# Eight-core decoder kernel: the halves of q and k of the narrow attentions, stacked by DMA through DRAM

## The chip, the cores and the metric

The kernel runs on the 8 cores of one Trainium2 chip, each core on its own eighth of the batch (8 of 64 sequences), with no traffic between cores. Each core has TensorE (PE in the profile), VectorE (DVE), ScalarE (ACT), GpSimd (POOL) and SyncE (SP). SP computes nothing here: it issues all DMAs, in program order, and waits for semaphores between them. The metric is device time in microseconds of the slowest core. A smaller time is better.

## The reference

Two decoder layers run over `x` of 64 sequences x 128 tokens x 128 channels. Each sub-layer has a layer norm ahead of it and adds its result to `x`. Layer 0 is a causal self-attention with 16 heads of width 8, a cross-attention with 16 heads of width 64 over 77 context tokens, and a mixture of 8 experts with the two best weighted. Layer 1 is a self-attention with 16 heads of width 8 and a relative position bias, a cross-attention with 16 heads of width 8 over the 77 context tokens with a mask, and a feed-forward of 16 gated columns.

The three attentions of head width 8 are the "narrow" ones: `self0`, `self1` and `cross1`. Cut to what matters, each computes this, for every sequence:

```python
xn = layernorm(x)
q, k, v = xn @ Wq + bq, src @ Wk + bk, src @ Wv + bv       # src: xn, or the context in cross1
for h in range(16):                                         # head width 8
    s = q[:, h] @ k[:, h].T * scale + mask_or_bias          # 128 x 128 (128 x 77 in cross1)
    out[:, h] = softmax(s) @ v[:, h]
x = x + out @ Wo + bo
```

## The kernel before

Each core has 8 sequences, handled as 4 pairs. A pair of one sub-layer goes through a front (norm, projection of q, k and v), a middle (scores, softmax) and a back (weighted values, output projection). The program is written by steps: in a step the front of one pair, the middle of the pair before it and the back of the one before that stand together, cut in four quarters (`r` = 0 to 3). `NarrowChain` writes this order for PE, ACT, DVE and SP by hand, and each engine runs its own list in order. The chain has 4 pairs for `self0`, and 8 in a row for `self1` and then `cross1`; the wide cross-attention and the experts stand between them. Steps of neighbouring sub-layers overlap at the ends.

**Precision.** Products run in a rounded float32 form (fp32r). To keep the accuracy, q and k are each split in a high half `hi` (the rounded value) and a low half `lo` (the rest). ACT writes `hi` (`round_qk`, lines 545 and 546), DVE writes `lo` (`low_halves`, lines 613 and 616). Both lie as channel x token. One matmul with a contraction of 128 rows then gives the scores of 4 heads at a time: 4 heads x 8 channels x 4 copies, where q is stacked as (hi, lo, hi, lo) and k as (hi, hi, lo, lo). A set of 4 heads is a "group", and a head's place in it a "quad"; `k_wide` is a block-diagonal matrix with one block of 32 rows for each quad and zeros elsewhere.

**How the stack is made before.** `stack` (lines 422 to 430) multiplies `hi` and `lo` by selection matrices `sel`, 8 matmuls for k in quarter 1 and 8 for q in quarter 2. ACT copies the results out of PSUM (`copy_k`, line 572, and `copy_q`, line 553). SP then spreads k from `k_stack` to the four diagonal blocks of `k_wide`, on-chip memory to on-chip memory, with four DMAs of 32 partitions each (`spread_keys`, line 376). The scores of that pair (line 464) are the first work of the next step on PE. Behind them in the same quarter PE has the next pair's projection of q and k (lines 406 and 412), from which ACT makes the next `hi`.

**Queues.** SP is one queue. Beside the spreading it issues the loads of weights and of the context. Of the other DMAs, the ones of 65 rows (`columns_bc_wide` 65 x 512 and one `columns_wg` 65 x 16) are spoken of below. The DMAs issued between 219.5 and 234.2 us have these rows, each row one packet: `columns_rows` 16, `columns_bc_wide` 65, `columns_wg` 128 and 65, `columns_bg` 64, `columns_wc` and `columns_wp` 128 each, `columns_bp`, `columns_gain` and `columns_shift` 128 each, `bias_lines` 16. Between 189 and 194 us they are `self_w`, `self_cols`, `self_bo_wide`, `self_flip`, `cross_w`, `cross_cols`, `cross_bo_wide`, `cross_mask_raw` with 128 rows each, and `self_table` and `self_onehot` with 32 each. (The 1 MB load of `self_natural` is issued in the first of these stretches too, at 233.96 us, but its packets come behind 234.2 us.)

## Time and profile before

| What | Value |
|---|---|
| Runs | 451.18, 451.88, 455.81 us; median 451.88 us |
| Profiled execution | span 451.8 us on the slowest core, core 5; no other time is given for it |
| Spans of the cores | 446.5, 446.8, 446.7, 446.7 us on cores 0 to 3; 446.1, 451.8, 451.8, 447.2 us on cores 4 to 7 |
| Busy share of the slowest core | PE 91%, PE weight loads 77%, DVE 75%, ACT 52%, POOL 29% |
| DMA | 24,234 packets, 16.33 MB, mean 36 GB/s; the hardware queue's packets fill 14.3% of 16 engines' span |
| Chain that ended last | PE 72%, DVE 13%, ACT 7%, issue 6% |

The span runs from the first to the last instruction of the core. Busy time of PE counts pipelined matmuls, so a matmul "takes" 0.28 us in a row where the next one starts 0.12 us later; what a group of them costs is read from start to start. DMAs are issued on SP (SPq rows) and their packets run on 16 DMA engines. A transfer's landing time runs from its issue to its completion.

### The profile page before, as it was taken

How to read it: one execution, taken by the hardware profiler on the slowest of the kernel's cores; microseconds unless marked ns; L12 is line 12 of the kernel's file. 1: busy time of each engine (PE TensorE's matmuls, PEld its weight loads, DVE VectorE, ACT ScalarE, POOL GpSimd, SP SyncE). 2: the span in 40 equal slices, each digit the busy share in tenths (PEclk: the TensorE clock that was granted, in tenths of full speed). 3: DMA queues.
4: the chain of work that ended last, by engine and by line, in shares of the span. 5: the costliest groups of instructions: out<-in, count | busy, mean ns of one | idle time of the engine just before them, and what ended most of it. 6: DMA issues, size and time to landing. Idle time of an engine off the chain costs nothing.

```text
span 451.8 us, 9631 instructions; the slowest of 8 cores (446.1 to 451.8 us)
## 1 busy us (share of the span) xinstructions
PE 409.3 (91%) x3601; PEld 347.9 (77%) x3601; DVE 337.7 (75%) x885; ACT 235.5 (52%) x357; POOL 131.5 (29%) x192
## 2 busy tenths in 40 slices
PE   1689998989999998889999999999999999988984
PEld 0557786768798987779999999778888888775664
DVE  7479778969786876854776885888888777684875
ACT  1248884462635555452223334477776877875332
POOL 5501081012323364210376542510110111213432
PEclk9999999999999999989999999999999999997599
DMA  6501320000440000020321002022021101100001
GB/s 163 161 19 36 56 55 1 1 8 1 127 162 1 2 1 0 26 46 1 64 73 41 1 1 47 2 49 55 14 43 37 38 8 24 30 1 2 1 13 35
DMA packets 24234, 16.33 MB, mean 36 GB/s; under 512 B 8955, under 2 KB 22587, under 8 KB 23804
## 3 DMA queue, kind: packets, MB, share of 16 engines
q1 hardware_dynamic: 24188, 15.72, 14.3%
q8 instruction: 29, 0.48, 0.4%
q14 instruction: 17, 0.14, 0.1%
HBM read 9.70 MB, written 0.54 MB: 23 GB/s over the span
## 4 chain that ended last, share of the span: by engine, by line
PE 72%; DVE 13%; ACT 7%; issue 6%; POOL 0%; POOLq 0%; DVEq 0%; ACTq 0%
PE banks L474 9%; PE banks L1337 6%; PE banks L489 5%; PE banks L1322 3%; PE banks L464 3%; PE banks L1324 3%; PE banks L1323 3%; PE banks L1051 3%; PE banks L1015 3%; PE banks L426 3%; PE banks L428 2%; PE banks L1040 2%; PE banks L1026 2%; PE banks L497 2%; PE banks L1746 2%
## 5 line engine op out<-in xcount | busy, mean ns | idle before, releaser
L128 POOL TENSOR_TENSOR var_eps<-moments,eps_col 128x2 f32<-128x2 f32 x24 | 4.7, 196 | 166.2 <-DVE moments L123 166.2
L1382 ACT ACTIVATE moe_gate<-banks 128x512 f32<-128x512 f32 x32 | 19.1, 597 | 55.6 <-PE banks L1324 55.5
L587 DVE TENSOR_REDUCE narrow_b_row_max<-banks 128x4 f32<-128x512 f32 (+1 forms) x64 | 36.1, 581 | 12.8 <-PE banks L464 12.5
L1448 DVE TENSOR_TENSOR moe_hidden<-moe_gate,banks 128x512 f32<-128x512 f32 x32 | 21.9, 686 | 24.4 <-ACT moe_gate L1382 24.1
L533 ACT COPY narrow_b_probsT<-banks 128x1024 f32<-128x1024 f32 (+1 forms) x32 | 32.3, 1009 | 14.9 <-PE banks L474 14.9
L941 POOL TENSOR_TENSOR cross_probs<-cross_exps,cross_inv_sums 128x616 f32<-128x616 f32 x16 | 19.5, 1219 | 58.9 <-DVE cross_inv_sums L1208 58.9
L1337 PE MATMUL banks<-moe_wd,moe_hidden 128*128 128x128 f32 x256 | 34.5, 278 | 1.6 <-DVE moe_weighted L1432 1.1
L474 PE MATMUL banks<-ident,narrow_b_probs 128*128 128x128 f32 (+1 forms) x256 | 34.2, 276 | 1.5 <-ACT narrow_b_probs L526 1.2
L594 DVE TENSOR_TENSOR narrow_b_shifted<-banks,narrow_b_row_max 128x512 f32<-128x512 f32 (+1 forms) x64 | 35.4, 575 | 0.1
L1337 PEld LDWEIGHTS banks<-moe_wd,moe_hidden 128*128 128x128 f32 x256 | 31.2, 191 | 2.7 <-issue 1.9
L474 PEld LDWEIGHTS banks<-ident,narrow_b_probs 128*128 128x128 f32 (+1 forms) x256 | 28.3, 144 | 5.6 <-ACT narrow_b_probs L526 2.9
L587 DVE TENSOR_REDUCE narrow_a_row_max<-banks 128x4 f32<-128x512 f32 x32 | 21.0, 686 | 13.4 <-PE banks L464 13.2
L1107 ACT ACTIVATE cross_exps<-cross_shifted 128x616 f32<-128x616 f32 x16 | 11.5, 717 | 34.0 <-DVE cross_shifted L1175 34.0
L526 ACT ACTIVATE narrow_b_probs<-narrow_b_shifted 128x1024 f32<-128x1024 f32 (+1 forms) x32 | 28.7, 897 | 0.2 <-DVE narrow_b_shifted L594 0.2
L464 PE MATMUL banks<-narrow_b_k_wide,narrow_b_q_stack 128*128 128x512 f32 (+1 forms) x64 | 24.4, 402 | 0.0
L1169 DVE TENSOR_REDUCE cross_row_max<-banks 128x4 f32<-128x308 f32 x32 | 14.8, 475 | 12.0 <-PE banks L1015 11.9
L1120 ACT COPY cross_probsT<-banks 77x1024 f32<-77x1024 f32 x16 | 16.1, 1009 | 13.8 <-PE banks L1026 13.7
L1322 PE MATMUL banks<-moe_xnT_hi,moe_gate_hi 128*128 128x256 f32 x64 | 20.7, 324 | 1.1 <-ACT cross_probsT L1120 1.1
L1015 PE MATMUL banks<-cross_k_wide,cross_q 128*128 128x154 f32 x128 | 21.5, 294 | 0.0
L489 PE MATMUL banks<-narrow_b_probsT,narrow_b_v 128*32 128x128 f32 (+1 forms) x512 | 20.6, 279 | 0.6 <-ACT narrow_b_probsT L533 0.6
L594 DVE TENSOR_TENSOR narrow_a_shifted<-banks,narrow_a_row_max 128x512 f32<-128x512 f32 x32 | 21.0, 681 | 0.0
L533 ACT COPY narrow_a_probsT<-banks 128x1024 f32<-128x1024 f32 x16 | 16.2, 1011 | 8.7 <-PE banks L474 8.7
(301 smaller groups left out, 1270.6 us busy)
## 6 DMA issues: line engine op xcount, KB each, us to landing
narrow_a_k_wide<-narrow_a_k_stack SPq DMA_DIRECT2D x16, 128.0 KB, 2.6
narrow_b_k_wide<-narrow_b_k_stack SPq DMA_DIRECT2D x16, 128.0 KB, 2.6
narrow_b_k_wide<-narrow_b_k_stack SPq DMA_DIRECT2D x16, 78.0 KB, 2.1
moe_gate_raw<-in_moe_gate SPq DMA_DIRECT2D x1, 1024.0 KB, 6.5
moe_up_raw<-in_moe_up SPq DMA_DIRECT2D x1, 1024.0 KB, 10.3
moe_wd<-in_moe_down SPq DMA_DIRECT2D x1, 1024.0 KB, 12.9
self_natural<-bias_lines SPq DMA_DIRECT2D x1, 1024.0 KB, 6.0
x_all<-in_x SPq DMA_DIRECT2D x4, 128.0 KB, 4.4
```

What stands on the lines that cost most here:

```text
L464: pe.matmul(bank, self.buf.q_stack[:, p % 2, g, u * TOK:(u + 1) * TOK], self.buf.k_wide[:, p % 2, g, u, :, 0:self.KP], start=False, stop=T ...
L474: last = pe.transpose(self.banks_probsT[0:self.KL, h * TOK:(h + 1) * TOK], self.buf.probs[:, chunk % 2, h, 0:self.KL], self.core.ident[:, :])
L489: last = pe.matmul(self.bank_pv[32 * j:32 * j + 32, g * TOK:(g + 1) * TOK], self.buf.v[0:self.KL, p % 2, u, QUADS * g + j, :], self.buf.pr ...
L526: act.activation(self.buf.probs[:, chunk % 2, :, 0:self.KL], self.buf.shifted[:, chunk % 2, :, 0:self.KL], ACT.Exp).then_inc(self.s.probs_ ...
L533: act.copy(self.buf.probsT[0:self.KL, chunk % 2, :], self.banks_probsT[0:self.KL, :]).then_inc(self.s.probsT_ready, 1)
L587: dve.tensor_reduce(self.buf.row_max[:, r % 2, heads], self.banks_score[:, heads, 0:self.KL], AX.X, ALU.max).then_inc(self.s.max_ready, 1)
L594: dve.tensor_tensor(self.buf.shifted[:, r % 2, heads, 0:self.KL], self.banks_score[:, heads, 0:self.KL], self.buf.row_max[:, r % 2, heads] ...
L941: pool.tensor_tensor(self.probs[:, r % 2, :, :], self.exps[:, r % 2, :, :], self.inv_sums[:, r % 2, :].unsqueeze(2).to_broadcast([TOK, 8, ...
L1015: last = pe.matmul(self.banks_score[:, 4 * b + 2 * n:4 * b + 2 * n + 2, 0:CTX], self.q[:, par, tile, u * TOK:(u + 1) * TOK], self.k_wide[: ...
L1322: pe.matmul(out, self.w_hi[which][:, tile, :], self.xnT_hi[:, m % 2, :], start=True, stop=False)
L1337: last = pe.matmul(self.bank_down[m % 2][:, at:at + C], self.hidden[:, e % 2, f, u * TOK:(u + 1) * TOK], self.wd[:, e * F_TILES + f, :], s ...
L1448: dve.tensor_tensor(self.hidden[:, e % 2, :, :], self.gate[:, e % 2, :, :], self.bank_up[e % 2].rearrange("p (f t) -> p f t", f=self.F_TILES),
```

## The change

The selection matrices, the 16 selection matmuls of each pair, the two ACT copies and `k_stack` go. `hi` and `lo` become the two parts of one tile `halves`. As soon as `hi` is written, SP stores its k once and its q twice to DRAM, and the same for `lo`; then four loads fetch the stacked k into the diagonal blocks of `k_wide`, and one load fetches the stacked q. The columns of the weights are permuted on the host, so that the heads' channels lie as the DRAM lines need them. The loads of `cross0`'s weights move on SP from the very start to behind the first pair's stacking. Four guards that protected the freed PSUM banks change or go.

The core of the diff:

```diff
-    def spread_keys(self, sync, p):
+    def k_lines(self, parity, part):
+        width = 2 * self.KP
+        return bass.AP(tensor=self.k_rows.tensor, offset=parity * QUADS * 2 * 32 * 256 + part * 32 * width,
+                       ap=[[2 * 32 * width, QUADS], [width, 32], [1, width]])
+
+    def store_half(self, sync, p, part, ready):
 
         n = self.base + p
-        wait_for(sync, self.s.k_copied, n + 1)
+        wait_for(sync, ready, n + 1)
+        wait_for(sync, self.s.q_stack_ready, 16 * (n - 1))
+        wait_for(sync, self.s.k_ready, 16 * QUADS * (n - 1))
+        halves = self.buf.halves[:, p % 2, part, :].bitcast(F32)
+        sync.dma_start(self.k_lines(n % 2, part), halves[:, 256:256 + 2 * self.KP]).then_inc(self.s.k_stored, 16)
+        for copy in range(2):
+            sync.dma_start(self.q_rows[n % 2, :, part, copy], halves[:, 0:256]).then_inc(self.s.q_stored, 16)
+
+    def stack_rows(self, sync, p):
+
+        n, width = self.base + p, 2 * self.KP
+
+        wait_for(sync, self.s.score_psum, (n - 1) * 8)
+        wait_for(sync, self.s.k_stored, 16 * 2 * (n + 1))
         sync.wait_ge(self.s.zeroed[p % 2], self.buffer_set)
-
-        wait_for(sync, self.s.score_psum, (n - 1) * 8)
         for j in range(QUADS):
-            rows = slice(32 * j, 32 * j + 32)
-            sync.dma_start(self.buf.k_wide[rows, p % 2, :, :, j, 0:self.KP].bitcast(F32),
-                           self.buf.k_stack[rows, :, :, 0:self.KP].bitcast(F32)).then_inc(self.s.k_ready, 16)
+            rows = bass.AP(tensor=self.k_rows.tensor, offset=(n % 2) * QUADS * 2 * 32 * 256 + j * 2 * 32 * width,
+                           ap=[[0, 2], [GROUPS * width, 2 * HD], [1, GROUPS * width]])
+            sync.dma_start(self.buf.k_wide[32 * j:32 * j + 32, p % 2, j, 0:GROUPS * width].bitcast(F32),
+                           rows).then_inc(self.s.k_ready, 16)
+        wait_for(sync, self.s.q_stored, 16 * 4 * (n + 1))
+        sync.dma_start(self.buf.q_stack[:, p % 2, :, :].bitcast(F32),
+                       self.q_rows[n % 2].rearrange("j a b (d g) c -> (j a b d) g c", g=GROUPS)).then_inc(
+                           self.s.q_stack_ready, 16)
...
     def scores(self, pe, r, p, b):
         n, u, g = self.base + p, r // 2, 2 * (r % 2) + b
         if r == 0 and b == 0:
-            wait_for(pe, self.s.q_stack_ready, n + 1)
+            wait_for(pe, self.s.q_stack_ready, 16 * (n + 1))
             wait_for(pe, self.s.k_ready, 16 * QUADS * (n + 1))
...
     def round_qk(self, act, p):
         n = self.base + p
         wait_for(act, self.s.qk_psum, n + 1)
-        wait_for(act, self.s.k_stack_psum, n - 1)
...
+        wait_for(act, self.s.q_stored, 16 * 4 * (n - 1))
+        wait_for(act, self.s.k_stored, 16 * 2 * (n - 1))
...
-        if r == 2 and front:
-            front.spread_keys(sync, front_pair)
+        if r == 1 and front:
+            front.store_half(sync, front_pair, 0, front.s.hi_ready)
+            front.store_half(sync, front_pair, 1, front.s.lo_ready)
+            front.stack_rows(sync, front_pair)
...
-                    cross0.setup_sync(sync)
...
+                    if (step, r) == (0, 2):
+                        cross0.setup_sync(sync)
...
-                    if (step, r) == (-1, 0):
-                        core.zero_selectors(dve)
...
-                        core.prepare_vector(dve)
...
+    q_rows = nc.dram_tensor("narrow_q_rows", (2, QUADS, 2, 2, 32, 2 * TOK), F32, kind="Internal").ap()
+    k_rows = nc.dram_tensor("narrow_k_rows", (2, QUADS, 2, 32, 2 * TOK), F32, kind="Internal").ap()
```

On SP, around the first pair of `self1` (tile names with `narrow_b`): before, with the DRAM lines of the bias ahead of it and the context load behind it.

```order
L299 DMA bias_lines<-self_line 16x256
L302 DMA self_natural<-bias_lines 128x16x128
L376 DMA narrow_b_k_wide<-narrow_b_k_stack 32x8x128 x12
L364 DMA narrow_b_ctxT<-in_ctxT 128x2x78
L376 DMA narrow_b_k_wide<-narrow_b_k_stack 32x8x128 x4
```

And in the changed kernel, from the same place, one pair and the start of the next:

```order
L282 DMA bias_lines<-self_line 16x256
L285 DMA self_natural<-bias_lines 128x16x128
L362 DMA narrow_k_rows<-narrow_b_halves 4x32x256
L364 DMA narrow_q_rows<-narrow_b_halves 4x32x256 x2
L362 DMA narrow_k_rows<-narrow_b_halves 4x32x256
L364 DMA narrow_q_rows<-narrow_b_halves 4x32x256 x2
L376 DMA narrow_b_k_wide<-narrow_k_rows 32x1x1024 x4
L379 DMA narrow_b_q_stack<-narrow_q_rows 128x1024
```

Four DMAs for a pair have become eleven. The stores' destination has 4 as its first dimension, and the loads of k have a source that begins with a repeat of 2 (`[0, 2]` in the diff). The loads stand behind the stores on the same queue.

On PE, the first pair of `self0` (tile names with `narrow_a`), from the projection of v to the next pair's transposes: before, the first and the last two of the 16 selection matmuls.

```order
L419 MATMUL banks<-self_w,narrow_a_xnT 128x128 x2
L426 MATMUL banks<-narrow_a_hi,sel 128x256
L428 MATMUL banks<-narrow_a_lo,sel 128x256
...
L398 MATMUL banks<-ident,narrow_a_xn 128x128 x2
L462 MATMUL banks<-self_mask_bf,ident_bf 128x512
L464 MATMUL banks<-narrow_a_k_wide,narrow_a_q_stack 128x512
```

And in the changed kernel:

```order
L423 MATMUL banks<-self_w,narrow_a_xnT 128x128 x2
L402 MATMUL banks<-ident,narrow_a_xn 128x128 x2
L448 MATMUL banks<-self_mask_bf,ident_bf 128x512
L450 MATMUL banks<-narrow_a_k_wide,narrow_a_q_stack 128x512
L448 MATMUL banks<-self_mask_bf,ident_bf 128x512
L450 MATMUL banks<-narrow_a_k_wide,narrow_a_q_stack 128x512
L410 MATMUL banks<-narrow_a_xnT,self_w 128x256
L416 MATMUL banks<-narrow_a_xnT,self_w 128x256
```

The selection matmuls are gone, and nothing else moves on PE. The scores (line 450 now) still stand ahead of the next pair's projection of q and k (lines 410 and 416), and they are what waits for the stacked q and k.

## Rows read from the trace of the kernel before

**Rows 1.** The page, part 1: busy time and share of PE and DVE.

```profile
PE 409.3 (91%) x3601; PEld 347.9 (77%) x3601; DVE 337.7 (75%) x885; ACT 235.5 (52%) x357; POOL 131.5 (29%) x192
```

**Rows 2.** The page, part 4: the chain that ended last, by engine and line.

```profile
PE 72%; DVE 13%; ACT 7%; issue 6%; POOL 0%; POOLq 0%; DVEq 0%; ACTq 0%
PE banks L474 9%; PE banks L1337 6%; PE banks L489 5%; PE banks L1322 3%; PE banks L464 3%; PE banks L1324 3%; PE banks L1323 3%; PE banks L1051 3%; PE banks L1015 3%; PE banks L426 3%; PE banks L428 2%; PE banks L1040 2%; PE banks L1026 2%; PE banks L497 2%; PE banks L1746 2%
```

**Rows 3.** Windows, one step of self1 and one of cross1; columns in the first line.

```profile
core 5: us, PE busy (x) PEld busy (x) DVE busy (x) ACT busy (x) POOL busy (x), PEclk, DMA share, GB/s
303.40:320.40 17.00, 17.00 (x162) 14.27 (x161) 14.16 (x31) 12.24 (x16) 1.59 (x3) 1.00 0.17 37
353.10:367.20 14.10, 13.47 (x154) 11.50 (x153) 10.22 (x31) 10.53 (x17) 1.51 (x4) 1.00 0.14 30
```

**Rows 4.** Timeline (start us, us, engine, line, operation), first and last of eight k-stack matmuls.

```profile
306.19 0.36 PE L426 MATMUL banks<-narrow_b_hi,sel 128*128 128x256 f32 x1
...
307.10 0.28 PE L428 MATMUL banks<-narrow_b_lo,sel 128*128 128x256 f32 x1
```

**Rows 5.** Timeline: selectors, k's hi of two self0 pairs, first scores of first and last.

```profile
1.24 1.76 DVE L156 MEMSET sel<- 128x2048 f32 x1 [1.24 <-PEq L2322]
...
13.53 0.47 ACT L546 ACTIVATE narrow_a_hi<-banks,self_cols 128x256 fp32r<-128x256 f32 x1
...
23.69 0.98 PE L464 MATMUL banks<-narrow_a_k_wide,narrow_a_q_stack 128*128 128x512 f32 x1
...
27.67 0.47 ACT L546 ACTIVATE narrow_a_hi<-banks,self_cols 128x256 fp32r<-128x256 f32 x1
...
71.64 0.58 PE L464 MATMUL banks<-narrow_a_k_wide,narrow_a_q_stack 128*128 128x512 f32 x1
```

**Rows 6.** Timeline: halves and first scores of pairs in self1 and cross1.

```profile
264.44 0.47 ACT L546 ACTIVATE narrow_b_hi<-banks,self_cols 128x256 fp32r<-128x256 f32 x1
...
286.40 0.39 PE L464 MATMUL banks<-narrow_b_k_wide,narrow_b_q_stack 128*128 128x512 f32 x1
...
302.92 0.47 ACT L546 ACTIVATE narrow_b_hi<-banks,self_cols 128x256 fp32r<-128x256 f32 x1
304.48 0.47 DVE L616 SCALAR_TENSOR_TENSOR narrow_b_lo<-banks,self_cols,narrow_b_hi 128x256 fp32r<-128x256 f32 x1
...
317.59 0.40 PE L464 MATMUL banks<-narrow_b_k_wide,narrow_b_q_stack 128*128 128x512 f32 x1
319.95 0.47 ACT L546 ACTIVATE narrow_b_hi<-banks,self_cols 128x256 fp32r<-128x256 f32 x1
...
334.60 0.40 PE L464 MATMUL banks<-narrow_b_k_wide,narrow_b_q_stack 128*128 128x512 f32 x1
...
392.80 0.41 PE L464 MATMUL banks<-narrow_b_k_wide,narrow_b_q_stack 128*128 128x312 f32 x1
```

**Rows 7.** The page, part 6: DMA issues, KB each, us to landing.

```profile
narrow_b_k_wide<-narrow_b_k_stack SPq DMA_DIRECT2D x16, 128.0 KB, 2.6
self_w<-in_self_w SPq DMA_DIRECT2D x2, 256.0 KB, 2.6
out_dram<-x_all SPq DMA_DIRECT2D x4, 128.0 KB, 1.8
```

**Rows 8.** The tile k_wide: issue time of its DMAs on SP, ns min/median/max.

```profile
L376 SPq DMA_DIRECT2D narrow_b_k_wide<-narrow_b_k_stack x32: 585/596/1536, 273.0 to 388.0; - x32
```

**Rows 9.** Windows: two of large loads, one of a store to DRAM.

```profile
10.00:14.00 4.00, 3.12 (x8) 1.85 (x8) 2.03 (x12) 1.21 (x3) 1.69 (x3) 1.00 0.96 311
128.00:130.00 2.00, 2.00 (x18) 1.86 (x18) 1.73 (x4) 0.00 (x0) 0.00 (x0) 1.00 0.89 350
437.40:438.10 0.70, 0.70 (x8) 0.69 (x7) 0.66 (x4) 0.00 (x0) 0.00 (x0) 1.00 0.50 143
```

**Rows 10.** DMA queues, packets on the hardware queue: 219.5 to 234.2, then 188.9 to 198.

```profile
q1 hardware_dynamic: 1164, 0.92, 28.3%
q1 hardware_dynamic: 1248, 0.77, 40.4%
```

More of the change, by code:

```diff
@@ L232, in __init__ @@
     def __init__(self, core, sems, buf, name, phase, order, dram, scale_q, scale_out, last_front, buffer_set, setup_psum,
-                 context=None, causal=None, mask=None, relative=None, guards=None):
+                 rows, context=None, causal=None, mask=None, relative=None, guards=None):
         self.core, self.s, self.buf, self.phase, self.name = core, sems, buf, phase, name
@@ L241, in __init__ @@
         self.own = context is None
+        self.q_rows, self.k_rows = rows
         self.KL, self.KP = (TOK, TOK) if self.own else (CTX, CTXP)
@@ L420, in project_v, with keys_of @@
         last.then_inc(self.s.v_psum, 1)
-    def stack(self, pe, p, which, first_col, width, psum_sem):
-        for g in range(GROUPS):
-            out = self.banks_stack[:, g, 0:width]
-            pe.matmul(out, self.core.sel[:, 2 * which, g, :], self.buf.hi[:, p % 2, first_col:first_col + width],
-                      start=True, stop=False)
-            last = pe.matmul(out, self.core.sel[:, 2 * which + 1, g, :], self.buf.lo[:, p % 2, first_col:first_col + width],
-                             start=False, stop=True)
-        last.then_inc(psum_sem, 1)
-    def stack_k(self, pe, p):
-        wait_for(pe, self.s.q_stack_ready, self.base + p)
-        if p == 0:
-            pe.wait_ge(self.core.sel_ready, 1)
-            wait_all(pe, self.guards.get("stack", ()))
-        self.stack(pe, p, 1, 256, 2 * self.KP, self.s.k_stack_psum)
-    def stack_q(self, pe, p):
-        wait_for(pe, self.s.k_copied, self.base + p + 1)
-        self.stack(pe, p, 0, 0, 2 * TOK, self.s.q_stack_psum)
+    def keys_of(self, p, g, u):
+        first = (2 * g + u) * self.KP
+        return self.buf.k_wide[:, p % 2, :, first:first + self.KP]
     def scores(self, pe, r, p, b):
@@ L2054, in gpsimd, with decoder_program @@
             pool.tensor_tensor(self.y_rstd[:, :], self.y_var[:, :], core.minus_half[:, :], ALU.pow).then_inc(self.rstd_step, 1)
-def decoder_program(nc, d, lines, out):
+def decoder_program(nc, d, lines, rows, out):
     core = Core(nc)
@@ L2096, in decoder_program @@
     cross1 = NarrowAttention(core, narrow, second_buffers, "cross1", 4, 2, part("cross1"), 1.0, scale, last_front=12,
-                             buffer_set=2, setup_psum=[core.psum[:, 0, C:2 * C]], context=d["ctxT"], mask=d["mask"])
+                             buffer_set=2, setup_psum=[core.psum[:, 0, C:2 * C]], rows=rows,
+                             context=d["ctxT"], mask=d["mask"])
     self1.guards["front"] = [(self1.b_out_ready, 1), (self1.line_ready, 1), (cross1.b_out_ready, 1)]
     columns = GatedColumns(core, "columns", 5, part("columns"), out, core.psum[:, 3, 0:GatedColumns.COLS], {
-        "setup": [(narrow.q_stack_ready, 12)],
-        "front": [(narrow.q_stack_ready, 12)],
+        "setup": [(moe.weighted_ready, 16)],
+        "front": [(moe.weighted_ready, 16)],
         "cols": [(narrow.shifted_ready, 96)],
```

89 lines of the change are left out of this document (28 added, 61 removed).

## The prediction, as it was put on record before the changed kernel ran

> **What bounds the kernel now.** I read the page first. PE is busy 91% of the span, DVE 75% [rows 1], and the chain that ended last is PE for 72% [rows 2]. The selection matmuls (lines 426 and 428) have 3% and 2% of that chain, some 23 us: the most that their removal can give. The windows of one step come next [rows 3]: in self1 PE is busy for all 17.0 us of a step and DVE for 14.2; in cross1 PE for 13.5 of 14.1. So the narrow steps run at PE's pace, with DVE close behind in self1.
>
> The timeline then shows how much time q and k have to reach the next scores. In self1 `hi` is complete at 302.92 + 0.47 = 303.4 us, `lo` at 304.95, and the scores of that pair start at 317.59 [rows 6]: 14.2 us after `hi`. From first scores to the next pair's complete `hi` it is 320.42 - 317.59 = 2.8 us. In self0 the first pair has 14.0 to 23.69, 9.7 us [rows 5]. Call L the time from `hi` to scores that the new path needs. Scores stand ahead of the next projection on PE, so a step can't be shorter than 2.8 + L. The forecast is a question of L.
>
> **What the change removes.** Eight selection matmuls go from 306.19 to the last start at 307.10, plus one spacing: 1.0 us [rows 4]. Two such groups make 1.9 to 2.0 us a pair, somewhat less in cross1. ACT loses two copies; nothing waits for it once the matmuls are gone, so I cost that at nothing. The DVE selectors of the start go too, 1.76 us of memset at 1.24 us [rows 5]; the norm behind it waits for the load of x as well, so between 0 and 1.8 us; I take 0. The changed guards name work that is long done, and the new waits of ACT and DVE are for stores of two pairs before, done as well: nothing.
>
> **What it adds: issue.** One pair has eleven DMAs on SP in place of four. One issue takes 0.6 us on this queue [rows 8], so 6.6 us a pair. SP has nothing else to do in a step but a context load, and its waits hold nobody but those behind it in the queue. Issue alone fits.
>
> **What it adds: transfer.** For a pair of self0 or self1 the stores are 6 x 131 KB = 786 KB, the loads of k 4 x 131 KB = 524 KB, the load of q 524 KB: 1.83 MB, where 0.52 MB moved before. In cross1 the k transfers are 80 KB each. Which engines carry them decides. The two windows of the queue [rows 10] tell something on that. The second has ten DMAs of 8 x 128 + 2 x 32 = 1088 rows, and 1248 packets: 160 more, 16 for each DMA, one end-of-transfer packet for each of 16 engines. In the first the rows add up to 994 and the packets to 1164: 170 more for eleven DMAs. Nine times 16 is 144, and the two DMAs of 65 rows have the other 26, 13 each, the largest divisor of 65 below 16. So a DMA is cut over as many engines, at most 16, as divide its first dimension. No DMA here has two different first dimensions. In the change the stores go from 128 partitions to a destination that begins with 4, and the loads of k from a source that begins with a repeat of 2 to 32 partitions. An engine can only take equal pieces if both sides are cut alike, so I take four engines for a store, two for a load of k, and 16 for the load of q.
>
> The Trainium skill, "DMA: Bandwidth & Descriptors", section "Why a DMA increments its semaphore by 16 and not by 1", says that a DMA runs on the largest number up to 16 that divides the slowest dimension of both sides. By that rule the stores have 4 and the loads of k 2 engines, as I take it; the 13 of this trace agree, and no row shows the mixed case. Without it the first rival below is the sum. The same page, section "Anatomy of one DMA — SWDGE (gpsimd) path", has about 2.0 us plus bytes at 436 GB/s for a transfer on all engines, an estimate of 2.3 us for each of the 131 KB ones; that speaks for that rival, and the landings of 1.8 to 2.6 us [rows 7] agree with it for DMAs on 16 engines.
>
> **The price of an engine.** A busy engine moves 311 / (0.96 x 16) = 20.2, 350 / (0.89 x 16) = 24.6 and, with rows of 512 B to DRAM, 143 / (0.50 x 16) = 17.9 GB/s [rows 9]. I take 22 for the stores with rows of 1 KB and 24.6 for loads with 4 KB; 17.9 is the slow end for both. What lies around a transfer is 1.8 us of landing [rows 7] less 8.2 KB / 17.9 GB/s = 0.5: 1.3 us.
>
> The engines that load k also carry stores, in issue order: 786 KB / 4 = 197 KB at 22 is 8.9 us; 524 / 2 = 262 KB at 24.6 is 10.7; their share of q, 33 KB, is 1.3. With 1.3 around it L = 22.2 us. In cross1: stores (160 + 524) / 4 = 171 KB, 7.8 us; k 160 KB, 6.5; L = 16.9. If loads and stores lay on different engines the k chain alone would be about 20; at 17.9 GB/s throughout L is 28.8.
>
> **The sum,** from the first scores of a pair to those of the next, with 0.1 us for the mask matmul or 0.5 for the bias matmuls ahead of line 464:
> - self0: 14.0 + 22.3 = 36.3 for the first; second 4.4 (28.1 - 23.7, still slow there, [rows 5]) + 22.3 + 1.5 for cross0's 2 MB of weights, now queued behind the first pair's loads: 28.2; two more of 2.8 + 22.3 = 25.1. The fourth pair's scores start at 114.7, not 71.64: +43.
> - self1, first pair: before, 264.9 to 286.4, 21.5 us, hidden in the experts' tail [rows 6]; now 22.7: +1.
> - Three steps from 286.40 to 334.60 took 48.2; now 3 x 25.5 = 76.5: +28.
> - Four steps to 392.80 took 58.2; now 4 x (2.8 + 17.0) = 79.2: +21.
>
> That is +93. The 2 us of PE a step are no gain, since PE then waits some 10 us a step. With such idle time PE may also run its front part slowly, as at the start, where scores took 0.98 us for 0.58 later and scores to `hi` 4.4 for 2.8 [rows 5]: 0 to 1.6 us a step. Slow throughout, 15 us of PE work would be 30 and longer than the step, +5 each. I take 0.7 x 10 = +7. Sum +100 on the span of 451.8, which is the median of the runs (451.88) within 0.1: **552 us**. Its own range: 525 (k chain alone, no slow PE) to 605 (half of the way to 17.9 GB/s, slow PE).
>
> **Rivals.**
> 1. *The transfers spread over all 16 engines* (the cut follows the on-chip side, 128 and 32 rows, as the 32-row DMAs of before do). The last store of k is issued by 2.5 us, lands by 4.5; loads are issued to 6.9; q lands 3.3 later: L = 10.2. The step could be 13.5, so PE sets it: 17.0 less 1.9, held near by DVE's 14.2. At 1.5 us for eleven steps, 1 us lost in the first pair: 452 - 16 = 436. Faster, if L stays under some 12 us. For it: every DMA of before with 16, 32 or 128 rows used 16 engines. Against it: unequal sides. Chance 0.11.
> 2. *Stores on 4, loads of k on 16.* Stores end at 10.2, q is issued then and lands at 13.3: steps of 16.5 in self0 and self1 and 15 in cross1, about the old ones; +3.7 in the first pair, 2 in the one short step of self1: 457. Chance 0.05.
> 3. *Stores on 16, loads of k on 2.* k is stored by 4.5; 5.5 + 10.7 + 1.3 = 17.5: steps of 20.8, 16.5 in cross1; +23 in self0, +14 in self1, +5 in cross1: 493. Chance 0.05.
>
> The forecast has 0.79.
>
> **Range and chances.** The forecast's own 525 to 605 leaves perhaps a tenth of its 0.79 outside. Reaching down over the third rival, 490 to 610 holds about 0.79. A change of 1% is what these runs can tell from none. Faster by over 1%: rival 1, 0.11. Within 1%: part of rival 2, 0.02. Slower: 0.87.
>
> **What would show it.** The stores' landings grow with their place in the queue, to about 9 us for the last; the four loads of k land 3 us apart, the last some 20 us after `hi`; PE waits at the first scores of every narrow step, about 10 us in self1 and 6 in cross1, with a DMA as releaser; steps are 25 and 20 us; cross0 and the experts keep their time. In the trace, the end packets of a pair drop from 16 for each DMA to 4 and 2. Landings of 2 to 3 us for all, and steps near 15 us, would be the first rival. Two loads of k landing quickly would show that the number of engines was wrong, and PE rows of twice the duration that the clock term was too small.

## The result and the profile after

The changed kernel takes **574.99 us** (median of 5 runs, 574.53 to 599.45) where the kernel before takes 451.88 beside it (450.03 to 455.81). The ratio is 1.267, with a 95% interval of 1.261 to 1.273: 123 us longer. Predicted were 552, within 490 to 610. The profiled execution took 574.88 us; its slowest core spans 573.1, where 451.8 stood before. Here and below, a highest time far above its median (599.45 here) is an execution in which the cores of one die were granted a lower clock, and the ratios leave such executions out.

The page, parts 1 and 2, of the changed kernel: busy time and share of each engine, and the clock that TensorE was granted in 40 slices, in tenths.

```profile
PE 412.2 (72%) x3409; PEld 341.1 (60%) x3409; DVE 335.7 (59%) x880; ACT 214.5 (37%) x333; POOL 131.4 (23%) x192
PEclk9998696969999999999999989596969778779689
```

PE has 192 matmuls fewer and is still busy 3 us longer than in [rows 1], because part of its work runs at a lower clock: 5 to 8 tenths in many slices of the narrow attentions, 9 elsewhere. Its share fell from 91% to 72%.

The chain that ended last, part 4 of the page, by engine:

```profile
PE 40%; DMA 36%; DVE 10%; SPq 5%; issue 4%; ACT 4%; POOL 0%; POOLq 0%; DVEq 0%; ACTq 0%
```

And part 5, the groups at the head of the scores: count, busy time and mean ns, then idle time ahead of them and what ended it.

```profile
L448 PE MATMUL banks<-self_mask_bf,ident_bf 128*128 128x512 bf16 x32 | 14.9, 465 | 54.1 <-DMA narrow_a_q_stack<-narrow_q_rows 53.7
L445 PE MATMUL banks<-self_bias_hi,self_flip_r 128*128 128x512 f32 x32 | 16.6, 518 | 35.5 <-DMA narrow_b_q_stack<-narrow_q_rows 35.3
L448 PE MATMUL banks<-cross_mask_bf,ident_bf 128*128 128x312 bf16 x32 | 10.8, 342 | 28.3 <-DMA narrow_b_q_stack<-narrow_q_rows 28.2
```

DMA had no share in [rows 2]; now it has 36% of the chain, and SP's issuing 5%. The last column of the three groups holds the answer to the question of where the time went: PE stood idle 54.1 + 35.5 + 28.3 = 118 us before the first scores of the twelve pairs (self0, self1, cross1), with the load of q as releaser. PE's idle time as a whole rose by as much, from 451.8 - 409.3 = 42.5 us to 573.1 - 412.2 = 160.9.

One pair of self1 from complete `hi` (371.0) to its first scores, on SP's queue: start, duration, line, transfer.

```profile
371.03 0.57 SPq L362 DMA_DIRECT2D narrow_k_rows<-narrow_b_halves  x1
371.64 1.13 SPq L364 DMA_DIRECT2D narrow_q_rows<-narrow_b_halves  x2
373.01 0.50 SPq L362 DMA_DIRECT2D narrow_k_rows<-narrow_b_halves  x1
373.56 1.76 SPq L364 DMA_DIRECT2D narrow_q_rows<-narrow_b_halves  x2
379.07 2.52 SPq L376 DMA_DIRECT2D narrow_b_k_wide<-narrow_k_rows  x4
381.73 0.32 SPq L379 DMA_DIRECT2D narrow_b_q_stack<-narrow_q_rows  x1
```

The same stretch in windows of 2 us. The last three columns are the granted clock, the mean share of the 16 DMA engines and GB/s.

```profile
core 6: us, PE busy (x) PEld busy (x) DVE busy (x) ACT busy (x) POOL busy (x), PEclk, DMA share, GB/s
375.00:377.00 2.00, 2.00 (x28) 1.67 (x20) 2.00 (x6) 1.25 (x2) 0.00 (x0) 1.00 0.27 88
379.00:381.00 2.00, 2.00 (x13) 1.53 (x12) 1.74 (x5) 1.46 (x3) 0.00 (x0) 1.00 0.27 96
383.00:385.00 2.00, 1.09 (x21) 0.70 (x19) 1.33 (x6) 1.86 (x3) 0.14 (x1) 1.00 0.70 170
387.00:389.00 2.00, 0.00 (x0) 0.00 (x0) 0.00 (x0) 0.00 (x0) 0.00 (x0) 0.92 0.13 53
389.00:391.00 2.00, 0.00 (x0) 0.00 (x0) 0.00 (x0) 0.00 (x0) 0.00 (x0) 0.50 0.13 51
391.00:393.00 2.00, 0.00 (x0) 0.00 (x0) 0.00 (x0) 0.00 (x0) 0.00 (x0) 0.50 0.12 50
```

From 373 to 381 the share stays at 0.27 with 86 to 96 GB/s: 0.27 x 16 = 4.3 engines, 20 to 22 GB/s each. Those are the stores; their packets run from 372.2 to 381.4 us, and the first packet of a load of k begins at 381.2. From 387 on the share is 0.13 with 50 to 53 GB/s: two engines, some 25 GB/s each, the loads of k. Between 383 and 387 the load of q and the next context use all engines. Meanwhile every compute engine has run out of work. After 387 the granted clock falls from 1.00 to 0.50, the lower of TensorE's two levels (1.2 GHz).

The packets confirm the count. Queue and number of packets in 371.5:394 of the changed kernel:

```profile
q1 hardware_dynamic: 1344, 1.92, 27.1%
```

The data rows are 6 x 128 for the stores, 4 x 32 for k, 128 for q and 256 for the context: 1280. That leaves 64 end packets, which is 6 x 4 + 4 x 2 + 16 + 16.

The end of the wait on PE, first matmuls after it, and the same matmuls of that pair some 5 us later:

```profile
393.73 0.79 PE L445 MATMUL banks<-self_bias_hi,self_flip_r 128*128 128x512 f32 x1 [9.64 <-DMA narrow_b_q_stack<-narrow_q_rows]
394.32 0.63 PE L446 MATMUL banks<-self_bias_lo,self_flip_r 128*128 128x512 f32 x1
394.75 0.63 PE L450 MATMUL banks<-narrow_b_k_wide,narrow_b_q_stack 128*128 128x512 f32 x1
...
400.84 0.39 PE L446 MATMUL banks<-self_bias_lo,self_flip_r 128*128 128x512 f32 x1
```

Step by step, against the kernel before. "Step" is from the first scores of a pair to those of the next.

| stretch | before, us | after, us | more | forecast |
|---|---|---|---|---|
| self0, to the fourth pair's first scores | 71.6 | 122.0 | 50.4 | 43 |
| to self1's first scores (cross0, experts) | 214.8 | 216.5 | 1.7 | 1 |
| self1, three steps | 48.2 | 84.7 | 36.5 | 28 |
| cross1, four steps | 58.2 | 88.9 | 30.7 | 21 |
| from the last pair's first scores to the end | 59.0 | 61.0 | 2 | 0 |
| slow clock, as a term of its own | | | in the rows above | 7 |
| sum | | | 121.3 | 100 |

### The profile page after: what moved, and what is told of

It is laid out like the page before. It is cut to its first block, busy times and chain, and to the rows that moved or that the text cites. A ratio compares the mean times of both kernels' runs of the same rounds, so it can differ in the third digit from the quotient of the medians.

```text
span 573.1 us, 9296 instructions; the slowest of 8 cores (566.9 to 573.1 us)
## 1 busy us (share of the span) xinstructions
PE 412.2 (72%) x3409; PEld 341.1 (60%) x3409; DVE 335.7 (59%) x880; ACT 214.5 (37%) x333; POOL 131.4 (23%) x192
## 4 chain that ended last, share of the span: by engine, by line
PE 40%; DMA 36%; DVE 10%; SPq 5%; issue 4%; ACT 4%; POOL 0%; POOLq 0%; DVEq 0%; ACTq 0%
DMA narrow_b_q_stack<-narrow_q_rows 14%; DMA narrow_a_q_stack<-narrow_q_rows 9%; DMA narrow_q_rows<-narrow_a_halves 5%; DMA narrow_q_rows<-narrow_b_halves 4%; PE banks L1302 4%; DMA narrow_k_rows<-narrow_b_halves 3%; PE banks L980 2%; PE banks L1016 2%; SPq L364 2%; PE banks L460 2%; PE banks L1287 2%; SPq L376 2%; PE banks L1289 2%; PE banks L1288 2%; PE banks L1005 2%
## 5 line engine op out<-in xcount | busy, mean ns | idle before, releaser
L560 DVE TENSOR_REDUCE narrow_b_row_max<-banks 128x4 f32<-128x512 f32 (+1 forms) x64 | 36.5, 583 | 80.3 <-PE banks L450 79.1
L448 PE MATMUL banks<-self_mask_bf,ident_bf 128*128 128x512 bf16 x32 | 14.9, 465 | 54.1 <-DMA narrow_a_q_stack<-narrow_q_rows 53.7
L445 PE MATMUL banks<-self_bias_hi,self_flip_r 128*128 128x512 f32 x32 | 16.6, 518 | 35.5 <-DMA narrow_b_q_stack<-narrow_q_rows 35.3
L448 PEld LDWEIGHTS banks<-self_mask_bf,ident_bf 128*128 128x128 bf16 x32 | 3.4, 107 | 61.8 <-DMA narrow_a_q_stack<-narrow_q_rows 54.9
L460 PE MATMUL banks<-ident,narrow_b_probs 128*128 128x128 f32 (+1 forms) x256 | 36.9, 291 | 4.6 <-ACT narrow_b_probsT L519 2.9
L460 PEld LDWEIGHTS banks<-ident,narrow_b_probs 128*128 128x128 f32 (+1 forms) x256 | 30.9, 155 | 10.4 <-issue 6.9
L1413 DVE TENSOR_TENSOR moe_hidden<-moe_gate,banks 128x512 f32<-128x512 f32 x32 | 21.9, 686 | 22.6 <-ACT moe_gate L1347 22.4
L448 PE MATMUL banks<-cross_mask_bf,ident_bf 128*128 128x312 bf16 x32 | 10.8, 342 | 28.3 <-DMA narrow_b_q_stack<-narrow_q_rows 28.2
L445 PEld LDWEIGHTS banks<-self_bias_hi,self_flip_r 128*128 128x128 f32 x32 | 7.0, 218 | 39.1 <-DMA narrow_b_q_stack<-narrow_q_rows 36.3
L450 PE MATMUL banks<-narrow_b_k_wide,narrow_b_q_stack 128*128 128x512 f32 (+1 forms) x64 | 28.3, 463 | 0.0
L1072 ACT ACTIVATE cross_exps<-cross_shifted 128x616 f32<-128x616 f32 x16 | 11.5, 717 | 34.1 <-DVE cross_shifted L1140 34.1
L448 PEld LDWEIGHTS banks<-cross_mask_bf,ident_bf 128*128 128x128 bf16 x32 | 3.4, 107 | 31.8 <-DMA narrow_b_q_stack<-narrow_q_rows 29.1
L1134 DVE TENSOR_REDUCE cross_row_max<-banks 128x4 f32<-128x308 f32 x32 | 14.8, 475 | 12.1 <-PE banks L980 11.9
## 6 DMA issues: line engine op xcount, KB each, us to landing
narrow_a_q_stack<-narrow_q_rows SPq DMA_DIRECT2D x4, 512.0 KB, 11.9
```

Of the source, the lines that this page charges most:

```text
L445: pe.matmul(bank, self.flip_r[:, :], self.bias_hi[:, heads, :], start=True, stop=False)
L448: pe.matmul(bank, self.core.ident_bf[:, :], self.mask_bf[:, :].unsqueeze(1).to_broadcast([TOK, QUADS, self.KP]), start=True, stop=False)
L450: pe.matmul(bank, self.buf.q_stack[:, p % 2, g, u * TOK:(u + 1) * TOK], self.keys_of(p, g, u), start=False, stop=True).then_inc(self.s.sco ...
L460: last = pe.transpose(self.banks_probsT[0:self.KL, h * TOK:(h + 1) * TOK], self.buf.probs[:, chunk % 2, h, 0:self.KL], self.core.ident[:, :])
L560: dve.tensor_reduce(self.buf.row_max[:, r % 2, heads], self.banks_score[:, heads, 0:self.KL], AX.X, ALU.max).then_inc(self.s.max_ready, 1)
L1413: dve.tensor_tensor(self.hidden[:, e % 2, :, :], self.gate[:, e % 2, :, :], self.bank_up[e % 2].rearrange("p (f t) -> p f t", f=self.F_TILES),
```

## The experiments

My theory: the time from `hi` to the scores sets the narrow steps, and in it the number of DMA engines that a transfer is given, four for a store and two for a load of k. The rivals: the round trip through DRAM is as long on all 16 engines (issue and landings of eleven dependent DMAs), only one of the two kinds of transfer matters, or the slow clock is a large part. Each experiment names its change against the changed kernel, unless said otherwise. "L" is from complete `hi` to the first scores line 450, as in the prediction.

**1. The same eleven transfers, on 16 engines.** Only the order of the rows in DRAM differs, so that both sides of each DMA begin with a dimension that 16 divides.

```diff
-                       ap=[[2 * 32 * width, QUADS], [width, 32], [1, width]])
+                       ap=[[2 * GROUPS * width, QUADS * HD], [width, GROUPS], [1, width]])
...
-                           ap=[[0, 2], [GROUPS * width, 2 * HD], [1, GROUPS * width]])
+                           ap=[[GROUPS * width, 2 * HD], [0, 2], [1, GROUPS * width]])
...
-    q_rows = nc.dram_tensor("narrow_q_rows", (2, QUADS, 2, 2, 32, 2 * TOK), F32, kind="Internal").ap()
+    q_rows = nc.dram_tensor("narrow_q_rows", (2, QUADS * HD, 2, 2, GROUPS, 2 * TOK), F32, kind="Internal").ap()
```

> The change with another order of the stacked rows and of the DRAM lines (quad, channel, b, a), so that each of the same eleven DMAs of a pair, with the same bytes, begins with 128 and 32 rows (stores), 16 and 32 (loads of k) or 128 (load of q). Theory (a DMA runs on as many engines as divide both first dimensions): all on 16 engines; DMA share over 0.5 in the stacking, q landed 10 to 11 us after hi, steps of 15 to 16 us in self1, and 436 to 450 us. Rival (the way through DRAM costs what it costs, by bytes and round trips): landing some 23 us after hi as before, 560 to 580 us.

Measured: 454.83 us (452.23 to 459.83, 10 runs), before 454.23; ratio 1.002, interval 0.998 to 1.006. The same bytes and the same number of DMAs, and all of the 120 us are back; the time still lies 5 us above the 436 to 450 that I expected. One self1 pair on SP, then two windows of it:

```profile
308.59 0.56 SPq L362 DMA_DIRECT2D narrow_k_rows<-narrow_b_halves  x1
309.19 1.22 SPq L364 DMA_DIRECT2D narrow_q_rows<-narrow_b_halves  x2
310.52 0.52 SPq L362 DMA_DIRECT2D narrow_k_rows<-narrow_b_halves  x1
311.08 1.22 SPq L364 DMA_DIRECT2D narrow_q_rows<-narrow_b_halves  x2
312.82 2.44 SPq L376 DMA_DIRECT2D narrow_b_k_wide<-narrow_k_rows  x4
315.30 0.56 SPq L379 DMA_DIRECT2D narrow_b_q_stack<-narrow_q_rows  x1
```

```profile
core 7: us, PE busy (x) PEld busy (x) DVE busy (x) ACT busy (x) POOL busy (x), PEclk, DMA share, GB/s
311.00:313.00 2.00, 2.00 (x30) 1.67 (x28) 1.99 (x4) 0.60 (x2) 0.00 (x0) 1.00 0.60 205
317.00:319.00 2.00, 2.00 (x24) 1.38 (x24) 1.63 (x4) 1.84 (x4) 0.00 (x0) 1.00 0.96 314
```

The loads of k are issued 4.2 us after the first store, not 8.0, and the transfers reach a share of 0.96. L is 12.3 to 12.8 in the covered pairs of self1 where it was 24 (q lands 11.1 to 12.1 us after `hi` there; the rest is work that PE still has ahead of the scores), and the clock stays at 1.00 in these windows. PE's waits between 285 and 395 us, in total, times and longest:

```profile
PE banks L448 <- DMA narrow_b_q_stack<-narrow_q_rows: 3.9, 3, 1.9
```

At most 1.9 us of a wait for DMA is left in a pair there. (The first two pairs of self0 still wait, 8.8 and 4.0 us.) So it was the number of engines, and neither DRAM nor the count of DMAs. The second half of this result is that it is not faster than before either; experiments 5 to 9 are about that.

**2. Only q's stores on 16 engines** (eight DMAs of 32 rows, both copies in one, for four of 128 rows; k as in the change).

```diff
-        for copy in range(2):
-            sync.dma_start(self.q_rows[n % 2, :, part, copy], halves[:, 0:256]).then_inc(self.s.q_stored, 16)
+        for j in range(QUADS):
+            rows = slice(32 * j, 32 * j + 32)
+            sync.dma_start(self.q_rows[n % 2, j, part].rearrange("b r c -> r b c"),
+                           halves[rows, 0:256].unsqueeze(1).to_broadcast([32, 2, 256])).then_inc(self.s.q_stored, 16)
```

> The change with only q's stores cut otherwise: one DMA for each quad of 32 rows, both copies in it, 8 in place of 4 for a pair; k's stores (4 engines) and loads (2) as in the change. Theory: 524 KB leave the four engines, the last k is stored some 2 us earlier, and k's loads start behind it at once; hi to scores 19 to 20 us in self1 in place of 23.8, steps 4 us shorter in self0 and self1, 4 in cross1: 520 to 535 us. Rival (DRAM path by bytes): 570 or more, since bytes are the same and SP issues four DMAs more.

Measured: 556.85 us (4 runs, 555.98 to 576.74), ratio 1.227 (1.217 to 1.237). The direction is right, but 18 us came back of the 40 to 55 that I expected. Windows of a self1 pair whose loads of k were issued at 366.87, and whose first scores came only after 382:

```profile
core 6: us, PE busy (x) PEld busy (x) DVE busy (x) ACT busy (x) POOL busy (x), PEclk, DMA share, GB/s
365.00:367.00 2.00, 2.00 (x14) 1.75 (x13) 1.98 (x6) 1.71 (x3) 0.00 (x0) 1.00 0.68 185
367.00:369.00 2.00, 1.81 (x16) 1.55 (x15) 1.96 (x6) 0.76 (x2) 0.00 (x0) 1.00 0.02 6
375.00:377.00 2.00, 0.00 (x0) 0.00 (x0) 0.00 (x0) 0.10 (x1) 0.93 (x2) 1.00 0.14 55
379.00:381.00 2.00, 0.00 (x0) 0.00 (x0) 0.00 (x0) 0.00 (x0) 0.00 (x0) 0.50 0.13 51
```

The stores are through at 367, 6 us after the first issue instead of 10. But the loads of k are issued then, after the stores have landed, and nothing moves for 2 us (share 0.02) before two engines begin on them. In the change that start lay beside the last stores: issue at 379.1, first packet at 381.2. So earlier stores brought 2 us of issue, and L is 22 to 23 in self1, 1 to 2 less.

**3. Only the loads of k on 16 engines** (eight DMAs of 16 rows for four of 32 rows with a repeat; the stores stay on four).

```diff
-                           ap=[[0, 2], [GROUPS * width, 2 * HD], [1, GROUPS * width]])
-            sync.dma_start(self.buf.k_wide[32 * j:32 * j + 32, p % 2, j, 0:GROUPS * width].bitcast(F32),
-                           rows).then_inc(self.s.k_ready, 16)
+                           ap=[[GROUPS * width, 2 * HD], [1, GROUPS * width]])
+            for copy in range(2):
+                first = 32 * j + 16 * copy
+                sync.dma_start(self.buf.k_wide[first:first + 16, p % 2, j, 0:GROUPS * width].bitcast(F32),
+                               rows).then_inc(self.s.k_ready, 16)
```

> The change with only k's loads cut otherwise: each quad's 32 rows in two DMAs of 16 rows, 8 in place of 4 for a pair; all stores as in the change, on four engines. Theory: the 10.7 us of k's loads on two engines fall to about 1.5; stores end 11.2 us after hi, the load of q lands at about 14.5; steps of 18 us in self1 and 15 to 16 in cross1: 455 to 475 us. Rival (DRAM path by bytes): 570 or more.

Measured: 508.04 us (6 runs, 503.08 to 516.9), ratio 1.120 (1.111 to 1.129): 67 us back, where at least 100 were expected. SP in a self1 pair:

```profile
330.16 0.52 SPq L362 DMA_DIRECT2D narrow_k_rows<-narrow_b_halves  x1
...
338.12 4.28 SPq L378 DMA_DIRECT2D narrow_b_k_wide<-narrow_k_rows  x8
342.44 0.42 SPq L381 DMA_DIRECT2D narrow_b_q_stack<-narrow_q_rows  x1
```

The 11 us of two engines are gone, and 4.3 us of issue stand in their place, ahead of q's load: L is 15.9 to 17.5 in the covered pairs of self1, 14.7 to 16.1 in cross1. The two halves of the cause are thus of unequal weight. This form of the loads gives 67 us back, that of the stores 18, and experiment 1, which has both, 120. The 35 us between need no third cause. 3 pays 1.8 us a pair for issuing eight loads and not four, some 20 us in eleven steps, and keeps part of the slow clock: from first scores to `hi` its ten steps take 7 us more than in the kernel before. 2 issues four stores more, so that its loads of k come 6.0 us after `hi` and not 4.2 as in 1, again 1.8 us a pair. Together that is more than 35 us; how much of it each piece makes is not shown.

**4. The clock.** The changed kernel with idle matmuls of 128 x 512 on PE in front of the first scores (46 a pair in self0, 38 in self1, 44 in cross1), so that PE is busy while it waits. Their results are overwritten.

> The change, with matmuls that serve nothing (46 in self0, 38 in self1, 44 in cross1) on PE ahead of the first scores of each pair, where PE waits for the stacked q; their results are overwritten. Theory (the idle time lowers PE's clock, and the slow start of each step costs 1.2 us from first scores to hi): with PE busy in the wait, the front part takes 2.8 us again and the scores start 0.3 us sooner behind the load; ten steps of 1.2 to 1.5 us: 556 to 563 us. Rival (the front part is slow for another reason): 575, or more by what the filler overruns.

Measured: 567.35 us (4 runs, 566.79 to 568.6), ratio 1.251 (1.243 to 1.259), 7.6 less than the change. The mean granted clock rose from 0.90 to 0.97. The first scores of the pair after such a wait, on PE:

```profile
396.05 0.50 PE L458 MATMUL banks<-self_bias_hi,self_flip_r 128*128 128x512 f32 x1 [1.47 <-DMA narrow_b_q_stack<-narrow_q_rows]
396.38 0.39 PE L459 MATMUL banks<-self_bias_lo,self_flip_r 128*128 128x512 f32 x1
396.61 0.39 PE L463 MATMUL banks<-narrow_b_k_wide,narrow_b_q_stack 128*128 128x512 f32 x1
```

0.39 us a matmul, not 0.63, and from first scores to the next complete `hi` it is 2.8 us again in self1 and 2.2 in cross1, not 4.5 and 3.4. (One self1 step is left out of this: there the matmuls ended 4.4 us before the landing, the clock was at 0.50 again, and it took 3.9.) The ten steps became 12 us shorter together. Against it stands self1's first pair, where the matmuls ran 5 us past the landing (L 28.9), which is why the kernel came out 4 us above what was expected. So the slow clock cost about 12 us of the 121.

**5. Where the gain of the DMA path is.** Experiment 1 in which cross0's weights are loaded at the start again, as before the change.

```diff
                     for pair in range(1, PAIRS):
                         core.load_pair(sync, d["x"], pair)
+                    cross0.setup_sync(sync)
...
-                    if (step, r) == (0, 2):
-                        cross0.setup_sync(sync)
```

> The version on 16 engines (a_spread) with cross0's weight loads back where they were before, at the very start of SP's queue. Theory (the 2 MB of weights behind the first pair's load of q hold up the second pair's stores: its hi to scores was 15.6 us against 12.1 and 12.8 for the next ones): the second pair needs 12.5, 3 us less; the first pair stays near 13: 450 to 453 us where a_spread had 454.8. Rival (the second pair is late for another reason): no change.

Measured: 452.05 us (12 runs, 448.99 to 454.36), before 454.1; ratio 0.996 (0.993 to 0.999). The time is as expected, though the intervals of this ratio and of experiment 1's still overlap a little. On the slowest core the second pair's step in self0 fell from 19.9 to 15.4 us, and the first pair's L rose from 13.1 to 14.9. The medians of the eight cores say less: 17.1 to 15.5 for the step, 13.5 to 13.7 for L.

**6. The price of the matmuls alone.** The kernel before, with two of the eight selection matmuls of a stack from the second pair of each attention on. Three of four groups of heads are then not stacked.

```diff
-        for g in range(GROUPS):
+        for g in range(GROUPS if p == 0 else 1):
```

> The kernel before with 2 of the 8 selection matmuls of each group for all pairs but the first of each attention, so that most of q and k is stale there; the copies and the spreading stay. It tells what PE's time is worth without any way through DRAM. Nine pairs lose 12 matmuls, 1.4 us each, 12.8 us in all. Theory (PE sets the narrow steps): 439 to 443 us. Rival (DVE or the spreading's latency holds the step): 448 to 452.

Measured: 445.15 us (6 runs, 443.71 to 445.83), before 454.1; ratio 0.980 (0.976 to 0.983): 9 us, where 11 to 15 were expected; the rival's 448 is further off. The steps of self1 became 13.9, 15.9 and 15.9 (14.2, 17.0, 17.0 before), those of cross1 16.2, 13.0, 13.0 and 12.7 (16.2, 14.2, 14.1, 13.7). The second step of self1 in a window:

```profile
core 3: us, PE busy (x) PEld busy (x) DVE busy (x) ACT busy (x) POOL busy (x), PEclk, DMA share, GB/s
300.45:316.31 15.86, 15.86 (x150) 12.85 (x149) 13.91 (x29) 12.46 (x17) 1.39 (x2) 1.00 0.18 39
```

PE is busy for all of it: the step is still PE's, only shorter. Six of eight matmuls in each stack cost 1.1 us a step, where their rows add up to 1.5. Scaled to all eight matmuls, 9 x 8 / 6 = 12 us is an estimate for the nine pairs, and 12 x 12 / 9 = 16 us one for all twelve: the most that stacking for nothing would bring.

**7. Shorter issue.** Experiment 5 with q's stores and its load issued by GpSimd, so that the two queues issue side by side.

```diff
-            sync.dma_start(self.q_rows[n % 2, :, copy, part], halves[:, 0:256]).then_inc(self.s.q_stored, 16)
+            pool.dma_start(self.q_rows[n % 2, :, copy, part], halves[:, 0:256]).then_inc(self.s.q_stored, 16)
...
-        sync.dma_start(self.buf.q_stack[:, p % 2, :, :].bitcast(F32),
+        pool.dma_start(self.buf.q_stack[:, p % 2, :, :].bitcast(F32),
```

> As e_weights, with the four stores and the load of q issued by GpSimd's queue, and k's alone by SP. Theory (on 16 engines the way is bound by issuing eleven DMAs one after the other, 6.7 of 12.8 us): k's loads are issued 4 us after hi and q's load at 6 to 7; hi to scores 10 to 11 us in place of 12.3 to 12.8; steps fall to PE's own 15.1 in self1 and 12.5 to 13.5 in cross1: 436 to 444 us. Rival (bytes or round trips bind, or GpSimd issues too slowly): 450 or more.

Measured: 456.61 us (12 runs, 453.76 to 459.51), ratio 1.005 (1.003 to 1.008). A miss by 12 us at least, and even slower than experiment 5. From part 6 of the page, issues with KB each and us to landing; first this kernel, then experiment 5:

```profile
narrow_q_rows<-narrow_b_halves POOLq DMA_DIRECT2D x32, 128.0 KB, 2.6
narrow_b_q_stack<-narrow_q_rows POOLq DMA_DIRECT2D x8, 512.0 KB, 4.9
narrow_b_k_wide<-narrow_k_rows SPq DMA_DIRECT2D x16, 78.0 KB, 3.9
```

```profile
narrow_q_rows<-narrow_b_halves SPq DMA_DIRECT2D x32, 128.0 KB, 2.1
narrow_b_q_stack<-narrow_q_rows SPq DMA_DIRECT2D x8, 512.0 KB, 3.8
narrow_b_k_wide<-narrow_k_rows SPq DMA_DIRECT2D x16, 78.0 KB, 2.4
```

Issuing side by side starts q's load sooner, and the transfers then take longer to land: q's stores 0.5 us, its loads 1.1 (1.5 in self0), and in cross1 also the loads of k, by 1.5 us, though SP issues them as before. In a cross1 pair q's load was issued 6.2 us after `hi`, not 7.9, and landed after 11.1, not 11.4. But the last load of k landed after 12.0 us, not 9.6, and the scores came after 12.1, not 11.5. So what held the scores there was k, whose loads now run beside q's. Whether GpSimd's queue is slower by itself is not shown: its DMAs were never issued alone. In self1 it could bring nothing at all. Waits of PE between 306 and 324 us, in which a whole self1 step lies:

```profile
PE banks L471 <- ACT narrow_b_probsT L530: 0.2, 1, 0.2
```

There is no wait for a DMA: L is 12.8 us because PE has that much other work ahead of the scores. I had counted the shorter issue as shorter steps, where L had stopped being the bound.

**8 and 9. The first pair.** In experiment 5 the first pair of self0, which nothing covers, has L = 14.9 on the slowest core. These two split cross0's seven loads: in 8 the weights (4 x 512 KB) at the start and the three small ones after the first pair's load of q, in 9 the other way round.

```diff
         sync.dma_start(self.w_out[:, :, :], d["wo"]).then_inc(self.loaded, 16)
+
+    def setup_small(self, sync):
+        d = self.dram
         sync.dma_start(self.cols[:, :, :], d["cols"]).then_inc(self.loaded, 16)
...
+                    if (step, r) == (0, 2):
+                        cross0.setup_small(sync)
```

> As the version on 16 engines with cross0's weights loaded at the start, but the three small transfers of cross0 (columns, output bias, mask: 12, 64 and 38.5 KB) are issued by SP after the first pair's q load, not before its stores. In that version the first pair takes 14.9 us from hi to the first scores, where the later covered pairs of self0 show 11 to 12; the mask took 7.6 us to land and left two of the engines busy (45 GB/s, share 0.13) until 22 us, with the stores of hi and lo issued at 14.5 to 18.3 and the k loads only at 22.5. Theory (the last stores queue behind those small packets): k loads at about 20, first scores 2 to 2.5 us earlier, kernel 449.5 to 450.5 where 452.05 was, nothing else moved. Rival (the stores' own round trip or the three 512 KB weights set it): less than 0.5 us. Second rival: the mask's cast on DVE at 37.9 us, or the second pair's stores, now wait for the small transfers: 452 or more.

> The same version with the split turned round: the three small transfers of cross0 at the start, its weights (4 x 512 KB) by SP after the first pair's q load. Theory: first pair's hi to scores 12.5 to 13 (13.1 where all of cross0's loads came there), and the second pair's k loads no longer behind the slow small packets, so its step 15.5 where 19.9 was; the four weights take 5 to 6 us of all engines after 25 us, over before the second pair's stores at about 32. Kernel 449.5 to 451. Rival (the weights are wanted by the work of cross0 that covers self0's second and third pair, or collide with the second pair's stores): second pair 2 us or more longer, kernel 452 to 455.

Measured: 451.83 us for 8 (12 runs, 449.21 to 485.78), 452.00 for 9 (12 runs, 448.39 to 453.89), before 453.51; ratios 0.9957 (0.992 to 0.999) and 0.9948 (0.991 to 0.999). The first stores and the first load of k on SP, in 8:

```profile
14.04 0.64 SPq L362 DMA_DIRECT2D narrow_k_rows<-narrow_a_halves  x1
...
19.22 2.51 SPq L376 DMA_DIRECT2D narrow_a_k_wide<-narrow_k_rows  x4
```

The same in experiment 5:

```profile
14.49 0.63 SPq L362 DMA_DIRECT2D narrow_k_rows<-narrow_a_halves  x1
...
22.48 2.46 SPq L376 DMA_DIRECT2D narrow_a_k_wide<-narrow_k_rows  x4
```

In 8 the first load of k was issued 5.2 instead of 8.0 us after the first store, and L was 12.8 there and 13.2 in 9. These are single cores, and the cores differ. Over all eight, L was 11.9 to 14.9 in experiment 5 (median 13.7), 11.0 to 15.6 in 8 (12.3) and 11.9 to 13.5 in 9 (13.0). In 9 the small loads stand ahead of the stores too, but without the weights, and the first load of k was issued 4.1 to 4.5 us after the first store on every core. So the small loads add to the delay only behind the 2 MB of weights, which alone make it 4.2 to 7.9 us in 8, and with the small ones 5.5 to 8.2 in experiment 5. Both kernels came out above the 449.5 to 450.5 and 449.5 to 451 us that I expected. In whole-kernel times the gain of about 1 us can't be told from experiment 5, whose ratio has nearly the same interval. 5, 8 and 9 are 0.4 to 0.5% faster than the kernel before, each just outside its interval. That is the best that I found, and too little to call a better kernel.

## Why the prediction was right, and where its sum was off

- **The question.** That a step is L plus the way from first scores to the next `hi` held: in self1 after the change 23.8 + 4.5 = 28.3, and steps of 28.2 were measured. The selection matmuls' removal was no gain, as said.
- **Issue** at 0.6 us each held: 6.8 us for the eleven above. It stands ahead of the transfers only in part.
- **The engines.** Four for a store, two for a load of k, 16 for q: shown by the share (0.27 and 0.13), by the 64 end packets, and by experiment 1, in which the layout alone gave the time back. The Trainium skill, "DMA: Bandwidth & Descriptors", section "Why a DMA increments its semaphore by 16 and not by 1", has the largest number up to 16 that divides the slowest dimension of both sides. By that rule the stores had 4 and the loads 2, and the runs agree, for unequal sides too, which the trace before did not show.
- **The rates.** 22 and 24.6 GB/s an engine were taken; 20 to 22 and some 25 measured.
- **L was mis-sized**, with the matmuls ahead of line 450 in it: 23.8 us for 22.7 in self1 and 18.7 for 17.0 in cross1. In the self1 pair above, packets of the stores ran for 9.1 us for 8.9, and the loads behind them until 393.2, 11.8 us for 12.0, so these two terms held. What lies around the transfers was 1.8 us for 1.3: the first packet came 1.2 us after `hi`, and PE started 0.5 us after the last. The matmuls took 1.0 us for 0.5. In cross1 stores and loads took longer as well, 8.2 to 8.8 and 8.2 to 8.6 us for 7.8 each. In self0's first pair L was 26.1 for 22.3: cross0's weights, which I had put behind its loads and into the second pair (+1.5 there, where L was 22.4 and shows none of it), ran at a share of about 1 from 28 to 38 us, while that pair's loads of k were still under way. Over the pairs this makes 14 of the missing 21 us.
- **The clock term was mis-sized**, 7 us; experiment 4 puts it at 12. I had rows at both levels and took a middle value, but from the second pair on the waits ended at the lower level each time (granted clock 0.50): 4.5 us from scores to `hi` for 2.8 in self1, 3.4 for 2.2 in cross1. Against the 2.8 that the sum had for every step that is 11 us, 4 of the missing 21.
- **First pair of self1 with cross0 and the experts, and the tail:** +1.7 and +2, for +1 and 0, the rest of the 21. The last stretch was 55 to 61 us in all profiled executions here, so its 2 us have no cause that I could name.
- **The sign named for the stores' landings** could not be read: the page prints no landing for DMAs on fewer than 16 engines. In the trace's packets the last store ended 10.4 us after `hi` (about 9 were named) and the last load of k after 22.2 (some 20). The waits at the first scores, with a DMA as releaser, were there: 9.6 to 12.6 us in self1 but for its first pair (2.8) and 6.2 to 7.9 in cross1, for 10 and 6.
- **The first rival** had the mechanism that experiment 1 then made, with 436 us as its time; 454.8 were measured. In self1 q's load was issued 6.6 to 7.1 us after `hi`, as the rival had it (6.9), but landed 4.4 to 5.1 us later for its 3.3; in cross1 it was issued after 7.5 to 8.4. And its gain of 1.5 us a step came in two steps of self1 (15.6 for 17.0); the first became longer (15.1 for 14.2), and so did those of cross1 (14.9 for 14.6 on average), where L of 12 is no longer covered. The Trainium skill, "DMA: Bandwidth & Descriptors", section "Anatomy of one DMA — SWDGE (gpsimd) path", gives an estimate of 2.3 us for each 131 KB transfer on all engines, from a figure for DMAs that GpSimd issues. SP's stores landed after 2.1 to 2.4 us, which agrees, but its loads of k of the same size after 3.0 to 3.3. GpSimd's stores in experiment 7 landed after 2.4 to 2.6. Its loads of q took 4.9 to 5.9 us, where the same figure makes an estimate of 3.2 for their 524 KB: with other transfers in flight the measured landings count.
- **The second and third rival** had 457 and 493 us; experiments 3 and 2 gave 508 and 557. They are these cases only nearly: 3 has eight loads of k for four, and in 2 k's two stores stay on four engines. Both rivals left out the slow clock, which 2 still has nearly in full and 3 in part; the third rival also the 2 us between the issue of a load and its first bytes, the second that eight loads take 4.3 us to issue.

## What to carry to other kernels

Before moving a reshuffle into DMAs, look at the first dimension of both sides of each one: with 4 or a repeat of 2 in front, a transfer of 131 KB ran on four or two of 16 engines, and reordering the rows in DRAM was worth 120 us. Then ask what the moved work was worth at its place: here it was some 12 to 16 us at most, and the dependent round trip of eleven DMAs took 11 to 13 us even on all engines, so it pays only where other work covers that. And a wait that empties TensorE costs twice: twelve waits of 3 to 22 us cost a further 12 us through the clock.
